# Masked context by a matrix product, key blocks in pairs, and products of zeros on TensorE in a prologue

### What is the reference?

```python
q = shape(H @ Wq, Lq) * dph ** (-0.5)          # H = layernorm(x), 16 heads of 32
k = shape(T @ Wk, Lkv)                         # T = ctx_1024, 2 x 77 x 512
v = shape(T @ Wv, Lkv)
scores = jnp.einsum('bhqd,bhkd->bhqk', q, k)
ext = (1.0 - mask.astype(scores.dtype))[:, None, None, :] * jnp.finfo(scores.dtype).min
scores = scores + ext
attn = jax.nn.softmax(scores.astype(jnp.float32), axis=-1).astype(scores.dtype)
out = jnp.einsum('bhqk,bhkd->bhqd', attn, v)
...
x = x + jnp.tanh(g_xattn[0]) * _L0_xattn_ref(_layernorm(x), ctx_1024, mask, Wq, Wk, Wv, Wo)
x = x + jnp.tanh(g_ffn[0]) * _L0_ffn_ref(_layernorm(x), w_gate, w_up, w_down)   # blockwise FP4 on inputs, weights, hidden
```

### Which lines change?

The masked context is no longer made by VectorE from the transposed context. VectorE builds a 77 x 77 matrix for each batch (identity plus the share that a masked key takes of each kept row, rows of masked keys zero), and TensorE multiplies the context by it; ScalarE and VectorE cut high and low halves out of its result, one batch at a time. The keys are laid out with the group ahead of the batch, so that one instruction copies two groups. The order of ScalarE's first steps changes, as does that of two steps on the values. TensorE multiplies a zeroed buffer 13 times (512 columns each) before the context transposes, and 12 times before the first key projection.

```diff
--- before.py
+++ after.py
@@ -146,11 +146,10 @@
         ident, X, Fh, Fl = K["ident"], K["X"], K["Fh"], K["Fl"]
         Wqh, Wql, Woh, Wol = (sb(n, [P, KC, D], F16) for n in ("Wqh", "Wql", "Woh", "Wol"))
 
-        Kh, Kl = (sb(n, [P, BATCH, GROUPS, GK], F16) for n in ("Kh", "Kl"))
+        Kh, Kl = (sb(n, [P, GROUPS, BATCH, GK], F16) for n in ("Kh", "Kl"))
         Vh, Vl = (sb(n, [P, BATCH, 2, BLKS * SLOTS, VW], F16) for n in ("Vh", "Vl"))
         keep, hide = sb("keep", [P, BATCH, KEYS]), sb("hide", [P, BATCH, KEYS])
         kept, kept_inv, none = (sb(n, [P, BATCH]) for n in ("kept", "kept_inv", "none"))
-        context_sum, context_mean = sb("context_sum", [P, KC, BATCH]), sb("context_mean", [P, KC, BATCH])
         key_keep = sb("key_keep", [P, BATCH, BLKS])
         live = sb("live", [P, BATCH, BLKS * SLOTS])
 
@@ -200,11 +199,12 @@
         in_head = sb("in_head", [P, BLKS * SLOTS])
         mask_i = X[:, 8 * D:8 * D + BATCH * KEYS].rearrange("p (b k) -> p b k", b=BATCH).bitcast(I32)
         key_mask_i = X[:, 9 * D:9 * D + BATCH * BLKS].rearrange("p (b k) -> p b k", b=BATCH).bitcast(I32)
-        key_context = X[:, 6 * D:6 * D + KC * BATCH * KEYS].rearrange("p (c b k) -> p c b k", c=KC, b=BATCH)
-        filling = X[:, 4 * D:4 * D + KC * BATCH * KEYS].rearrange("p (c b k) -> p c b k", c=KC, b=BATCH)
+        mixing = X[0:KEYS, 6 * D:6 * D + BATCH * KEYS].rearrange("p (b k) -> p b k", b=BATCH)
         key_context_h, key_context_l = (F[:, 13 * D:13 * D + KC * BATCH * KEYS].rearrange("p (c b k) -> p c b k", c=KC, b=BATCH) for F in (Fh, Fl))
         gates_in, gates_tanh = sb("gates_in", [P, 2]), sb("gates_tanh", [P, 2])
 
+        idle_set = sem("idle_set")
+        idle_data = oTh[:]
         ident_in, ctx_in, small_in, mask_in = sem("ident_in"), sem("ctx_in"), sem("small_in"), sem("mask_in")
         raw_in = {n: [sem(f"raw_in_{n}{i}") for i in range(2)] for n in names}
         x_in = [sem(f"x_in{i}") for i in range(2)]
@@ -212,8 +212,8 @@
         eps_set, padded, zeroed = sem("eps_set"), sem("padded"), sem("zeroed")
         split_hi = {n: sem(f"split_hi_{n}") for n in names}
         split_lo = {n: sem(f"split_lo_{n}") for n in names}
-        mask_steps, context_steps, live_steps, live_done = sem("mask_steps"), sem("context_steps"), sem("live_steps"), sem("live_done")
-        context_kept, key_context_done = sem("context_kept"), sem("key_context_done")
+        mask_steps, mix_steps, live_steps, live_done = sem("mask_steps"), sem("mix_steps"), sem("live_steps"), sem("live_done")
+        key_ctxT = sem("key_ctxT")
         key_ctx_hi, key_ctx_lo = sem("key_ctx_hi"), sem("key_ctx_lo")
         tanhed, gates_done = sem("tanhed"), sem("gates_done")
         ctxT, ctx_hi, ctx_lo, ctx_lo_thrice, ctx_hi_thrice = sem("ctxT"), sem("ctx_hi"), sem("ctx_lo"), sem("ctx_lo_thrice"), sem("ctx_hi_thrice")
@@ -250,6 +250,17 @@
         def key_block(ap, g):
             return ap[:, (g % 2) * BATCH * KEYS:(g % 2 + 1) * BATCH * KEYS]
 
+        def key_rows(bank, i):
+            rows = slice(DH * i, DH * i + DH)
+            return key_banks[bank][rows, 0:2 * BATCH * KEYS].rearrange("p (m k) -> p m k", k=KEYS)
+
+        def key_place(F, bank, i):
+            rows = slice(DH * i, DH * i + DH)
+            return F[rows, 2 * bank:2 * bank + 2, :, i * KEYS:(i + 1) * KEYS].rearrange("p g b k -> p (g b) k")
+
+        def mixed(b):
+            return ring[b][:, 0:KC * KEYS].rearrange("p (c k) -> p c k", k=KEYS)
+
         @block.sync
         def _(sp):
             def load_x(j, a):
@@ -370,13 +381,13 @@
                 nc.scalar.activation(w_high[n][:, :, at], raw[n][:, :, at], ACT.Copy, scale=W_SCALE).then_inc(split_hi[n], 1)
 
             def context_high(b):
-                act.wait_ge(context_kept, b + 1)
+                act.wait_ge(ctxT, b + 1)
                 ps = prob_ps[:, b * 512:b * 512 + KC * KEYS].rearrange("p (c k) -> p c k", k=KEYS)
                 nc.scalar.activation(Ch[:, :, b, 0:KEYS], ps, ACT.Copy, scale=C_SCALE).then_inc(ctx_hi, 1)
 
-            def key_context_high():
-                act.wait_ge(key_context_done, 1)
-                nc.scalar.activation(key_context_h, key_context, ACT.Copy, scale=C_SCALE).then_inc(key_ctx_hi, 1)
+            def key_context_high(b):
+                act.wait_ge(key_ctxT, b + 1)
+                nc.scalar.activation(key_context_h[:, :, b, :], mixed(b), ACT.Copy, scale=C_SCALE).then_inc(key_ctx_hi, 1)
 
             def context_thrice():
                 act.wait_ge(ctx_hi, BATCH)
@@ -386,12 +397,9 @@
             def keys_high(bank):
                 act.wait_ge(zeroed, 2)
                 act.wait_ge(keys_ps, bank + 1)
-                for g in (2 * bank, 2 * bank + 1):
-                    for i in range(4):
-                        rows = slice(DH * i, DH * i + DH)
-                        ps = key_block(key_banks[bank][rows], g).rearrange("p (b k) -> p b k", k=KEYS)
-                        nc.scalar.activation(Kh[rows, :, g, i * KEYS:(i + 1) * KEYS], ps, ACT.Copy,
-                                             scale=K_SCALE / (C_SCALE * W_SCALE)).then_inc(keys_hi, 1)
+                for i in range(4):
+                    nc.scalar.activation(key_place(Kh, bank, i), key_rows(bank, i), ACT.Copy,
+                                         scale=K_SCALE / (C_SCALE * W_SCALE)).then_inc(keys_hi, 1)
 
             def values_high(i):
                 act.wait_ge(vals_cut, i + 1)
@@ -442,12 +450,13 @@
                 wait_past(act, pv, 2 * t + h - 1)
                 nc.scalar.activation(PTh[:, h, :], prob_ps[:, 0:PADDED], ACT.Copy).then_inc(pT_hi, 1)
 
+            key_context_high(0)
+            key_context_high(1)
+            split_high("k", column_halves[0])
+            split_high("k", column_halves[1])
+            ln_apply(0, 0)
             context_high(0)
             context_high(1)
-            split_high("k", column_halves[0])
-            key_context_high()
-            split_high("k", column_halves[1])
-            ln_apply(0, 0)
             split_high("q", column_halves[0])
             split_high("q", column_halves[1])
             x_high(0, 0)
@@ -540,36 +549,27 @@
                 dve.wait_ge(mask_steps, 5)
                 nc.vector.reciprocal(kept_inv[:], kept[:]).then_inc(mask_steps, 1)
 
-            def hide_keys():
-
-                ps = prob_ps[:].rearrange("p (b n) -> p b n", b=BATCH)[:, :, 0:KC * KEYS].rearrange("p b (c k) -> p c b k", k=KEYS)
-                for b in range(BATCH):
-                    dve.wait_ge(ctxT, b + 1)
-                    nc.vector.tensor_tensor(key_context[:, :, b, :], ps[:, :, b, :], keep[:, b, :].unsqueeze(1).broadcast_to([P, KC, KEYS]),
-                                            ALU.mult).then_inc(context_kept, 1)
-                dve.wait_ge(context_kept, BATCH)
-                nc.vector.tensor_reduce(context_sum[:], key_context, AX.X, ALU.add).then_inc(context_steps, 1)
-                dve.wait_ge(context_steps, 1)
-                dve.wait_ge(mask_steps, 6)
-                nc.vector.tensor_tensor(context_mean[:], context_sum[:], kept_inv[:].unsqueeze(1).broadcast_to([P, KC, BATCH]),
-                                        ALU.mult).then_inc(context_steps, 1)
-                dve.wait_ge(context_steps, 2)
-                for b in range(BATCH):
-                    nc.vector.tensor_tensor(filling[:, :, b, :], context_mean[:, :, b].unsqueeze(2).broadcast_to([P, KC, KEYS]),
-                                            hide[:, b, :].unsqueeze(1).broadcast_to([P, KC, KEYS]), ALU.mult).then_inc(context_steps, 1)
-                dve.wait_ge(context_steps, 2 + BATCH)
-                nc.vector.tensor_tensor(key_context, key_context, filling, ALU.add).then_inc(key_context_done, 1)
-
-            def key_context_low():
-                dve.wait_ge(key_ctx_hi, 1)
-                nc.vector.scalar_tensor_tensor(out=key_context_l, in0=key_context, scalar=C_SCALE, in1=key_context_h,
-                                               op0=ALU.mult, op1=ALU.subtract).then_inc(key_ctx_lo, 1)
-
-            def live_keys():
+            def mixing_matrix():
 
                 dve.wait_ge(small_in, 64)
                 nc.vector.tensor_copy(key_keep[:], key_mask_i).then_inc(live_steps, 1)
+                dve.wait_ge(mask_steps, 6)
+                dve.wait_ge(ident_in, 16)
+                for b in range(BATCH):
+                    nc.vector.scalar_tensor_tensor(out=mixing[:, b, :], in0=hide[0:KEYS, b, :], scalar=kept_inv[0:KEYS, b:b + 1],
+                                                   in1=ident[0:KEYS, 0:KEYS], op0=ALU.mult, op1=ALU.add).then_inc(mix_steps, 1)
+                dve.wait_ge(mix_steps, BATCH)
                 dve.wait_ge(live_steps, 1)
+                for b in range(BATCH):
+                    nc.vector.tensor_scalar(mixing[:, b, :], mixing[:, b, :], key_keep[0:KEYS, b, 0:1], None, ALU.mult).then_inc(mix_steps, 1)
+
+            def key_context_low(b):
```

(72 more changed lines are left out.)

### What does the profiler show before the change?

One profiled execution on the slowest core, in us unless ns is written; L12 is line 12 of the kernel. 1 busy time (PEld: TensorE's weight loads), 2 busy tenths in 40 slices (PEclk: granted clock), 3 DMA queues, 4 the chain that ended last, 5 costly groups with the idle time before them and its releaser, 6 DMA issues.

```text
span 1110.4 us, 21818 instructions
## 1 busy us (share of the span) xinstructions
PE 1059.3 (95%) x7632; PEld 629.3 (57%) x7632; DVE 915.5 (82%) x1653; ACT 486.6 (44%) x837; POOL 456.0 (41%) x594
## 2 busy tenths in 40 slices
PE   3799999999999978899999999999999999999998
PEld 3777878787878743344444444444444444444444
DVE  6788888888888867888888878888888887888867
ACT  5456666666666634333333433333333343333221
POOL 4457676767676733223323322322332332233120
PEclk9899999999999999999999999999999999999999
DMA  6111111111111000322332232232223223223213
GB/s 207 40 41 55 40 54 41 53 42 55 49 45 42 25 1 19 62 64 45 62 63 54 45 71 64 45 71 64 45 60 63 57 45 71 64 45 71 64 37 81
DMA packets 144209, 61.68 MB, mean 56 GB/s; under 512 B 128283, under 2 KB 130587, under 8 KB 144181
## 3 DMA queue, kind: packets, MB, share of 16 engines
q1 hardware_dynamic: 143461, 61.22, 22.8%
q10 hardware_dynamic: 720, 0.09, 0.1%
HBM read 21.71 MB, written 8.39 MB: 27 GB/s over the span
## 4 chain that ended last, share of the span: by engine, by line
PE 59%; DVE 1%; ACT 1%; POOL 1%; issue 0%; DMA 0%; SPq 0%; ACTq 0%; POOLq 0%; DVEq 0%
PE down_ps L1527 20%; PE gate_ps L1504 19%; PE up_ps L1504 19%; PE late_ps L1544 1%; DMA hTl<-h_l 0%; DVE h_neg L1343 0%; ACT squares L1189 0%; ACT z L1195 0%; DVE z_x L1299 0%; DVE h_x L1337 0%; POOL f_rstd L1133 0%; ACT h_h L1224 0%; ACT row L1185 0%; DVE z_amax L1285 0%; SPq L1087 0%
## 5 line engine op out<-in xcount | busy, mean ns | idle before, releaser
L1146 POOL TENSOR_TENSOR h_q<-h_neg,h_nscale 128x768 f32<-128x768 f32 (+1 forms) x62 | 99.9, 1611 | 323.6 <-DVE h_neg L1343 323.6
L1504 PE MATMUL gate_ps<-Fh,zTh 128*128 128x512 f16 (+1 forms) x384 | 139.5, 363 | 3.5 <-ACT silu L1212 2.3
L1504 PE MATMUL up_ps<-Fh,zTh 128*128 128x512 f16 (+1 forms) x384 | 139.5, 363 | 2.3 <-DVE h L1320 2.3
L1504 PE MATMUL up_ps<-Fl,zTh 128*128 128x512 f16 (+1 forms) x384 | 139.5, 363 | 0.0
L1504 PE MATMUL gate_ps<-Fl,zTh 128*128 128x512 f16 (+1 forms) x384 | 139.4, 363 | 0.0
L1504 PE MATMUL up_ps<-Fh,zTl 128*128 128x512 f16 (+1 forms) x384 | 139.4, 363 | 0.0
L1504 PE MATMUL gate_ps<-Fh,zTl 128*128 128x512 f16 (+1 forms) x384 | 139.3, 363 | 0.0
L1320 DVE SCALAR_TENSOR_TENSOR h<-up_ps,silu 128x512 f32<-128x512 f32 (+1 forms) x96 | 62.0, 646 | 88.3 <-PE up_ps L1504 87.4
L1527 PE MATMUL down_ps<-Fh,hTh 128*128 128x512 f16 x341 | 129.9, 381 | 3.5 <-DMA hTl<-h_l 3.5
L1212 ACT ACTIVATE silu<-gate_ps 128x512 f32<-128x512 f32 (+1 forms) x96 | 53.5, 558 | 178.5 <-PE gate_ps L1504 178.4
L1527 PE MATMUL down_ps<-Fl,hTh 128*128 128x512 f16 x341 | 129.8, 381 | 0.0
(11 more groups left out here) (213 smaller groups left out, 2728.0 us busy)
## 6 DMA issues: line engine op xcount, KB each, us to landing
w_raw<-in_units SPq DMA_DIRECT2D x33, 256.0 KB, 2.8
X<-in_x SPq DMA_DIRECT2D x32, 256.0 KB, 2.7
out_x<-X SPq DMA_DIRECT2D x32, 256.0 KB, 2.3
X<-in_Wk SPq DMA_DIRECT2D x2, 512.0 KB, 8.3
X<-in_Wq SPq DMA_DIRECT2D x2, 512.0 KB, 9.6
X<-in_Wv SPq DMA_DIRECT2D x1, 1024.0 KB, 10.7
X<-in_Wo SPq DMA_DIRECT2D x1, 1024.0 KB, 11.0
hTh<-h_h SPq DMA_TRANSPOSE x34, 3.6
```

The lines of the kernel that those rows point to most:

```text
L1146: nc.gpsimd.tensor_tensor(blocks(h_q[:, halves[i]]), blocks(h_neg[:, halves[i]]), block_scalars(h_nscale[:, half_blocks[i]], half_blocks[i ...
L1504: last = nc.tensor.matmul(dst[:, 0:width(c)].rearrange("p (u n) -> p u n", n=P), x[:, a, at], w[:, units + first:units + first + count, k, :],
```

### How long did it take before?

| | |
|---|---|
| time, median of 3 runs | 1111.01 us (1110.99 to 1111.08) |
| time of the profiled execution | 1112.26 us |
| its span | 1110.4 us |
| TensorE busy | 1059.3 us (95%) |
| VectorE busy | 915.5 us (82%) |
| ScalarE busy | 486.6 us (44%) |
| GpSimd busy | 456.0 us (41%) |
| context transposes on TensorE (L818) | 7.21 to 8.50 us |
| mask steps on VectorE | 6.57 to 8.0 us |
| first statistics on VectorE, released by the first x tile | 9.71 us |
| first key projection (L829), released by the low half on VectorE | 16.03 us, 128 to 130 ns from one product to the next |
| second key projection (L829) | 19.64 us, 67 ns from one product to the next |
| two VectorE passes of 308 columns with one 16-bit output (L526) | 0.85 us |
| second low half of Wk on VectorE (L520) | 15.90 to 17.1 us |
| first tile of the loop begins on VectorE (L609) | 33.35 us |

### Faster or slower?

About level: a run takes 0.13% more time than it did.

The changed kernel is a little slower: 1113.07 us median over 22 runs (1111.17 to 1114.91), against 1111.71 us for the kernel before over 22 runs on the same chips (1109.38 to 1114.01). The ratio is 1.0013, 95% interval 1.0007 to 1.0019, so about 1.4 us more. The executions of each kernel spread over 3.7 to 4.6 us, so a single trace is read here for when something happens in the prologue, and the medians for what it costs.

The account below looks back on a forecast made before the run. VectorE was taken to bound the prologue. Savings without waits sum to about 5 us; the wait eats the first, about 0.8 us of the key blocks stays: 1110.1 us, range 1107.4 to 1111.5 us.

Parts of the forecast that it names:

- the first saving: Prologue, VectorE: keep, sum, mean, fill and add passes removed, 10.53 to 14.1 us, 3.6 us; forecast as eaten by the wait.
- the wait for the last small load: Prologue: mixing matrix waits for all four small loads, the last landing at 11.4 us; VectorE, free at 8.0 us, stands.
- The eight mixing products end at 13 to 14 us: Prologue, TensorE: products follow four small steps ending at about 12.3 us; only then may ScalarE begin its highs.
- ScalarE cuts the weights at 14 to 16 us: Prologue: ScalarE does both contexts before key weights; VectorE's second low half at 17.3 us (17.1 before), first x low 22.4.
- Pairs of key blocks keep about 0.8 us: Prologue, VectorE: 1.7 us a block instead of 2.62; first 0.9 us hides behind ScalarE's q and v copies, second stays.
- The zero products buy little: Prologue, TensorE: over 4 us idle before the mixing matrix; key projection starts warm at about 17.7 us, ends near 19.2.
- The strongest way to the other side: Prologue, TensorE: twelve zero products at half clock start the key projection later, delaying x and q: 1112.0 us.
- If the small loads land near 8 us: Prologue, the other way the forecast could miss: small loads land near 8 us instead of 11.4 us, giving 1107.3 us.
- What VectorE gains in the prologue shifts the whole run: Prologue: VectorE idles 0.54 us from 9.71 to 33.35 us, other engines wait for it; the loops after are untouched.

### Why was the prediction wrong?

The forecast was 1110.1 us, about 0.9 us faster than before, in a range up to 1111.5 us; the measured median is 1113.07 us, 0.13% above before.

**The main cause of the measured slowdown** is that VectorE's mixing matrix waits for all four small loads, though it needs one. The last of them, g_ffn, landed at 11.6 us and VectorE idled 3.62 us for it; the product of the matrix with the context and, in both ScalarE's and VectorE's order, the cutting of Wk stand behind. With a semaphore for the key mask alone and nothing else altered, the wait was 0.19 us, the loop's first tile began at 30.74 us instead of 35.37 us, and the ratio to before went from 1.0013 to 0.9975. The order is the second half of the cause: without the zero products, and with the last load landing at 11.13 us both times, cutting Wk first brought the first tile from 34.91 to 33.05 us (33.35 before the change) and the ratio from 1.0014 to 0.9996.

- *VectorE bounds the prologue, and the first saving is eaten by the wait for the last small load.* Right, the landing forecast at 11.4 us and measured at 11.6. Of the 3.6 us of passes taken away, about 2.4 us were saved net of the new small steps; 5.32 us more idling stood against them.
- *The eight mixing products end at 13 to 14 us.* This is the step that failed. They started at 12.70 us, 0.4 us after the forecast end of the small steps, and ended at 16.4 us. The forecast gave them 0.7 to 1.7 us, about what the eight float32 transposes of the same shape in front take (1.29 us at half clock). They are two instructions each, about 220 ns apart at 1.2 GHz, and took 3.70 us. The fall of the clock in the pause had been reckoned for the zero products but not for the products in front of them. With TensorE's pause cut to 1.18 us they took 2.49 us, the first part at granted 1.00.
- *ScalarE cuts the weights at 14 to 16 us, second low half done at 17.3 us, first x low at 22.4 us against 22.3 us before.* This followed from that step and carried its error: weights from 16.76 to 18.75 us, second low half done at 20.2 us. Of the 2.76 us by which the weights began late, 2.4 us are the late end of the products and 0.36 us the second context's high half, which stands ahead of them. The 22.3 us are the end of the first x low in the kernel before; its end after is 25.2 us, so it came 2.9 us later than before where 0.1 us was forecast. These 2.8 us are more than the whole error of the sign: forecast 0.9 us faster, measured 1.4 us slower.
- *Pairs of key blocks keep about 0.8 us, the first block's gain hides behind ScalarE.* Right in mechanism: alone in the kernel before, they brought the first tile forward by 1.02 us, 0.18 us of it from an earlier x, VectorE stood 1.00 us for ScalarE's copy of Wv, and the ratio was 0.9987 (0.9977 to 0.9998). A block took 1.94 us, where 1.7 us was reckoned from passes over 128 rows. With 0.1 us lost and 0.8 us kept the forecast's own terms give 0.7 us, not the 0.9 us of its last line.
- *The zero products buy little.* True of this kernel: taken out alone, ratio 1.0014 against 1.0013. The reason given, a pause of over 4 us in which the clock falls, is what the trace shows: 4.53 us, then granted 0.50. But the key projection began at 21.00 us and not at 17.7, since the mixing products ended 2.4 us late and the twelve zero products behind them, at 0.50 until 20 us, took 4.97 us.
- *The strongest way to the other side: the twelve zero products delay the key projection, 1112.0 us.* They delayed it by 2.25 us, but VectorE worked without a pause from 17.84 us to the first x low and didn't see it. The time came out on that side for another reason. With Wk cut first they do bind: taken out then, they gave the first tile 1.43 us.
- *If the small loads land near 8 us, 1107.3 us.* The key mask did, the last load didn't; with a semaphore of its own for the key mask the matrix was begun at 8.17 us. The kernel was then 2.4 us faster than before by the medians and 2.8 us by the ratio, where this branch gave 3.7 us; the products took 2.49 us even so.
- *What VectorE gains in the prologue shifts the whole run.* Borne out by medians, not by the single pair of traces: with the first tile 2.61 us earlier than before the kernel was 2.8 us faster, with it 2.02 us later 1.4 us slower.

The range ended at 1111.5 us because the new chain, matrix to product to high to low, which is walked once for each context, was given no room for being longer than its terms. Also, the kernel before itself gave 1111.71 us as a median of 22 runs, 0.7 us above the three runs shown first. No run shortened the mixing products alone with the matrix as late, so what they cost by themselves is read from the traces and not from a time.

### What carries over to other kernels?

A wait on a semaphore shared by several loads is a wait for the last to land, and with engines that work in order it is paid by everything behind it: give a load that is needed early a semaphore of its own, or put behind the wait only work that needs it. When a pass moves from a vector engine to TensorE, cost the new product by its own kind, in float32 here two instructions for each product and 3.70 us for eight where 1.29 us was paid for eight transposes, and at the clock that TensorE will have after the pause in front of it. Products of zeros were only worth something here when the real work came before the clock had fallen again: the same 25 gained 1.43 us at the first tile with an early matrix, nothing with a late one, and cost 1.43 us where Wk was cut first and VectorE waited for the x transposes behind them.

### What did the runs show of the hardware?

A load of 0.5 KB took 8.9 us from issue to landing, while 5.6 MB were on their way over the other queue; a mask of 77 KB issued 1.94 us ahead of it took 5.6 us. The Trainium skill, "DMA: Bandwidth & Descriptors", section "Queues, rings and completion order", says that each DMA engine takes turns between the queues that have work for it, and that a completion is written only after the engine's earlier writes, of all its queues. No run here isolates which of these holds up the small loads.

The granted clock in the profile can't be trusted at the very start. With the zero products the window from 12 to 16 us shows 0.50 and the 16 product instructions take 3.70 us. Without them the same window shows 1.00, yet the same 16 instructions take 3.70 us (the granted clock is the first figure behind the five engines' busy times):

```profile
12.00:16.00 4.00, 3.70 (x16) 3.49 (x16) 1.45 (x5) 0.46 (x2) 1.16 (x4) 1.00 1.07 379
```

So there the time from one product to the next is the better witness: 128 ns for 154 columns is 1.2 GHz, 67 ns is 2.4 GHz.

A pause of the same length didn't always have the same effect: after 3.30 us TensorE was found at half clock in the trace of before (1.30 us for five transposes), after 3.31 us at full clock in the trace of after (0.74 us). TensorE had worked without a gap for 8.6 us ahead of each.
